# A mixing stage with another order of its split spectra, a later start of GpSimd's scaling and another operand order in the correction matmul

### What is the reference?

```python
# x: (32, 16, 256, 256) float32; layer 0 is a sample-dependent 3x3 convolution, layer 1 a Laplace neural operator
x = x + conv(group_norm(x))
alpha = fft2(group_norm(x))
A  = 1 / (omega1 - pole1)            # (256, i, k, m1)
Bm = 1 / (omega2 - pole2)            # (256, i, k, m2)
S  = einsum('ikpq,oikp,xikq->oxik', residue, A, Bm)
residue1 = einsum('biox,oxik->bkox', alpha, S)   # the stage that the change touches
x1 = ifft2(residue1).real
x  = x + x1 + x2                     # x2: the transient part, from the same A, Bm and residue
```

### Which lines change?

The float16 high and low parts (`HL`) get another layout: for each pair of spectrum columns the 32 samples follow each other with the two columns of the pair side by side, so that a read of the float32 spectrum takes two neighbouring values at a time and the float16 result is written contiguously. The matmuls of `products` then read the samples of one column with a step of two elements. The scale by H_SCALE leaves the split and goes into factors of earlier phases, and the low part becomes a plain subtraction. The two negations of a half become one instruction over both parts. `raw` on GpSimd waits for the spread copies of its half rather than for the low part. In `rest` the moving operand is read with eight neighbouring values at a time, and the result is written to PSUM with a step of 64 values, where it used to be read with a step and written contiguously.

```diff
--- before.py
+++ after.py
@@ -721,7 +721,7 @@
 
                         dve.wait_ge(r_done, n + 1)
                         dve.wait_ge(rr_stored, 16 * n + 16)
-                        dve.tensor_scalar(rr[:], psS[:, P:2 * P], 0.5 / PIX, None, ALU.mult).then_inc(rr_ok, 1)
+                        dve.tensor_scalar(rr[:], psS[:, P:2 * P], 0.5 / (PIX * H_SCALE), None, ALU.mult).then_inc(rr_ok, 1)
                 lk(ins)
                 sv = st[:].rearrange("p g h q (e v) -> p (g h) (q e) v", e=2)
                 cmv, sqv = (t.rearrange("p g h q -> p (g h) q") for t in (cm, sq))
@@ -756,7 +756,7 @@
                 lk(dve.tensor_tensor(sm[:, 6], sm[:, 6], sm[:, 5], ALU.add))
                 lk(dve.tensor_scalar(sm[:, 6], sm[:, 6], 0.5, None, ALU.mult))
                 lk(dve.reciprocal(r2[:], sm[:, 6]))
-                dve.tensor_scalar(r2[:], r2[:], back, None, ALU.mult).then_inc(scale_ok, 1)
+                dve.tensor_scalar(r2[:], r2[:], back, H_SCALE, ALU.mult, ALU.mult).then_inc(scale_ok, 1)
                 dve.tensor_copy(keep["std2"][:, bass.ds(n, 1), :], sm[:, 6:7])
                 for g in range(4, NG):
                     take_mean(g - 2)
@@ -1134,6 +1134,7 @@
             split(v(T32), most_x[:, 0].rearrange("p (a b o) -> p a b o", a=1, o=1).broadcast_to([P, C, P, 2]), v(T16[:, 0]), v(T16[:, 1]))
             link(dve.tensor_tensor(kv[:], keep["std2"][:], c_("keep8").rearrange("p (o g) -> p o g", o=1).broadcast_to([P, B, NG]), ALU.mult))
             link(dve.tensor_reduce(stdp[:], kv[:], AX.X, ALU.add))
+            link(dve.tensor_scalar(stdp[:], stdp[:], 1.0 / H_SCALE, None, ALU.mult))
 
         @block.scalar
         def _(act):
@@ -1175,7 +1176,7 @@
         mixing_tables(nc, io, keep, A16, T16, back, lift, stdp, same)
 
         D = [sb(f"D{r}", [P, B, P]) for r in range(4)]
-        high_low = [sb16(f"HL{r}", [P, 2, 2, 3, HEADS * B]) for r in range(2)]
+        high_low = [sb16(f"HL{r}", [P, 2, 2, 2, 2, HEADS * B]) for r in range(2)]
         Sc = [sb16(f"Sc{r}", [P, 2, 2 * UB, 32]) for r in range(2)]
         SB = [sb16(f"SB{r}", [P, 2, UB, P]) for r in range(2)]
         bd = [sb16(f"bd{r}", [P, 2, 2, C, P]) for r in range(2)]
@@ -1198,6 +1199,14 @@
             a = 64 * (u % 2) + 32 * x
             return D[2 * s + u // 2][:, :, a:a + 32]
 
+        def spectrum(g, s, u, x):
+
+            return half_block(g, s, u, x).rearrange("p n (k e) -> p k n e", e=2)
+
+        def pairs(t):
+
+            return t.rearrange("p q c m -> p (q c m)").rearrange("p (k n e) -> p k n e", n=B, e=2)
+
         def loaded(g, s):
             return 8 * g + 16 - 8 * s
 
@@ -1267,15 +1276,11 @@
             def low(g, s, u, x):
 
                 X = 2 * (NU * g + u) + x
-                v = half_block(g, s, u, x).rearrange("p n l -> p l n")
-                both = lambda part: high_low[x][:, part, :, 1:3].rearrange("p q c n -> p q (c n)")
-                turned = lambda part: high_low[x][:, part, :, 0]
-                sine = lambda part: high_low[x][:, part, :, 2]
+                hl = high_low[x]
                 dve.wait_ge(h_high, X + 1)
-                dve.scalar_tensor_tensor(out=both(1), in0=v, scalar=H_SCALE, in1=both(0), op0=ALU.mult, op1=ALU.subtract).then_inc(h_low, 1)
-                dve.tensor_scalar(turned(0), sine(0), -1.0, None, ALU.mult)
+                dve.tensor_tensor(pairs(hl[:, 1, 1]), spectrum(g, s, u, x), pairs(hl[:, 0, 1]), ALU.subtract).then_inc(h_low, 1)
                 dve.wait_ge(h_low, X + 1)
-                dve.tensor_scalar(turned(1), sine(1), -1.0, None, ALU.mult).then_inc(h_ok, 1)
+                dve.tensor_scalar(hl[:, :, 0, :, 0], hl[:, :, 1, :, 1], -1.0, None, ALU.mult).then_inc(h_ok, 1)
 
             def spread(U, u, x):
 
@@ -1332,8 +1337,7 @@
                 if u % 2 == 0 and x == 0:
                     act.wait_ge(d_in[2 * s + u // 2], loaded(g, s))
                 act.wait_ge(mixed, 4 * (NU * g + u) + 2 * x + 2)
-                act.activation(high_low[x][:, 0, :, 1:3].rearrange("p q c n -> p q (c n)"), half_block(g, s, u, x).rearrange("p n l -> p l n"), ACT.Identity,
-                               scale=H_SCALE).then_inc(h_high, 1)
+                act.activation(pairs(high_low[x][:, 0, 1]), spectrum(g, s, u, x), ACT.Identity).then_inc(h_high, 1)
 
             def columns(u, f, part):
 
@@ -1395,7 +1399,7 @@
 
             def raw(g, s, u, x):
 
-                pool.wait_ge(h_low, 2 * (NU * g + u) + x + 1)
+                pool.wait_ge(s_spread, 4 + 2 * (NU * g + u) + x + 1)
                 v = half_block(g, s, u, x)
                 pool.tensor_tensor(v, v, stdp[:].rearrange("p (n o) -> p n o", o=1).broadcast_to([P, B, 32]), ALU.mult).then_inc(raw_ok, 1)
 
@@ -1438,7 +1442,7 @@
                 for f in range(4):
                     m0 = 16 * (f // 2) + 8 * (f % 2)
                     pe.wait_ge(s_high, 4 * U + f + 1)
-                    pe.matmul(psG[:, f], minus_ident[:], Sc[u % 2][:, 0, :, m0:m0 + 8].rearrange("p n k -> p k n"),
+                    pe.matmul(psG[:, f].rearrange("p (k n) -> p n k", k=8), minus_ident[:], Sc[u % 2][:, 0, :, m0:m0 + 8],
                               start=False, stop=True, skip_group_check=True).then_inc(s_rest, 1)
 
             def products(g, s, u, x):
@@ -1451,18 +1455,19 @@
                 for f in (2 * x, 2 * x + 1):
                     pe.wait_ge(out_ok, 4 * U + f + 1)
                     acc = psX[:, f].rearrange("p (c b n) -> p c b n", c=2, b=HEADS)
-                    moving = [hl[:, r, f % 2].rearrange("p c (b n) -> p c b n", n=B) for r in range(2)]
+                    moving = [(hl[:, r, 1, f % 2], hl[:, r, :, f % 2, 0]) for r in range(2)]
+                    column = lambda m, b: m.rearrange("p c (k n e) -> p c k n e", n=B, e=2)[:, :, b // 2, :, b % 2]
                     for b in range(HEADS):
                         terms = ((0, 0), (0, 1), (1, 0))
                         if u == 0 and x == 0 and f == 0 and b == 0:
 
                             for q in range(2):
                                 for t, (p, r) in enumerate(terms):
-                                    pe.matmul(acc[:, q, 0], S[:, p, q], moving[r][:, 1 + q, 0], start=(t == 0), stop=(t == 2))
+                                    pe.matmul(acc[:, q, 0], S[:, p, q], column(moving[r][0], 0)[:, q], start=(t == 0), stop=(t == 2))
                             continue
                         for q in range(2):
                             for t, (p, r) in enumerate(terms):
-                                mm = pe.matmul(acc[:, :, b], S[:, p, 2 * (HEADS * (f % 2) + b) + q], moving[r][:, 1 - q:3 - q, b],
+                                mm = pe.matmul(acc[:, :, b], S[:, p, 2 * (HEADS * (f % 2) + b) + q], column(moving[r][q], b),
                                                start=(q + t == 0), stop=(q + t == 3))
                     mm.then_inc(mixed, 1)
```

### Where does the old version spend its time?

The page is one execution under the profiler, slowest core; times in us unless marked ns, Lnnn a source line. Parts: engine busy times, 40 slices in busy tenths (PEclk is TensorE's granted clock), DMA queues, the critical chain, the costliest instruction groups (busy, mean ns, idle before and its releaser), DMA issues. The chain is left out here.

```text
span 7910.2 us, 207487 instructions
## 1 busy us (share of the span) xinstructions
PE 6266.3 (79%) x84432; PEld 5313.3 (67%) x84432; DVE 6051.0 (76%) x12809; ACT 3653.4 (46%) x4761; POOL 1746.4 (22%) x675
## 2 busy tenths in 40 slices
PE   0028888888888888889068888888888499999999
PEld 0027777777777777778046666666666388888888
DVE  8957777777777777777999999999999755555555
ACT  0024444444444444444056666676667433333333
POOL 4612212222222222221033333333333100000000
PEclk9989999999999999999578888888888699999999
DMA  8845555555555555553023323323323356666665
GB/s 344 333 71 99 99 96 101 102 101 101 98 96 97 91 97 98 102 102 73 22 98 130 127 111 130 130 108 130 129 111 128 100 155 171 170 170 170 170 170 149
DMA packets 925195, 1004.85 MB, mean 127 GB/s; under 512 B 65070, under 2 KB 903342, under 8 KB 903470
## 3 DMA queue, kind: packets, MB, share of 16 engines
q1 hardware_dynamic: 924334, 992.40, 47.4%
HBM read 587.44 MB, written 404.82 MB: 125 GB/s over the span
## 5 line engine op out<-in xcount | busy, mean ns | idle before, releaser
L1465 PEld LDWEIGHTS psX<-HL,SB 128*128 128x128 f16 x24384 | 967.6, 111 | 492.8 <-issue 360.1
L844 PE MATMUL psV<-ws,X 128*128 128x96 f16 x24768 | 1107.7, 209 | 234.9 <-issue 121.8
L844 PEld LDWEIGHTS psV<-ws,X 128*128 128x128 f16 x24768 | 1096.9, 100 | 244.5 <-issue 127.7
L803 POOL TENSOR_TENSOR X<-raw_x,X 128x2048 f16<-128x2048 f32 x192 | 683.2, 3559 | 2518.0 <-ACT raw_x L922 2518.0
L1465 PE MATMUL psX<-HL,SB 128*128 128x64 f16 x24384 | 994.3, 213 | 268.9 <-DVE SB L1285 221.3
L1285 DVE COPY SB<-Sc 32x2048 f16<-32x2048 f16 x768 | 1047.9, 1364 | 8.6 <-ACT Sc L1352 1.6
L934 ACT ACTIVATE halves<-psV 128x480 f32<-128x480 f32 (+2 forms) x544 | 312.2, 574 | 1293.5 <-PE psV L844 842.2
L1400 POOL TENSOR_TENSOR D<-D,stdp 128x1024 f32<-128x1024 f32 x256 | 562.0, 2195 | 1373.8 <-DVE HL L1275 1373.8
L1335 ACT ACTIVATE HL<-D 128x1024 f16<-128x1024 f32 x256 | 518.0, 2024 | 734.5 <-PE psX L1465 598.5
L859 PE MATMUL psV<-const,U 128*128 128x128 f32 x4096 | 551.0, 297 | 142.1 <-DVE U L712 118.7
L859 PEld LDWEIGHTS psV<-const,U 128*128 128x128 f32 x4096 | 534.0, 212 | 182.5 <-DVE U L712 123.2
(11 more groups left out here) (278 smaller groups left out, 10296.3 us busy)
## 6 DMA issues: line engine op xcount, KB each, us to landing
raw_x<-in_x SPq DMA_DIRECT2D x1248, 128.0 KB, 5.0
x_in<-in_x SPq DMA_DIRECT2D x32, 4096.0 KB, 12.4
coef<-U SPq DMA_DIRECT2D x128, 1024.0 KB, 8.9
D<-coef SPq DMA_DIRECT2D x64, 2048.0 KB, 12.8
coef<-D SPq DMA_DIRECT2D x64, 2048.0 KB, 8.1
G<-coef SPq DMA_DIRECT2D x128, 1024.0 KB, 10.6
out<-O SPq DMA_DIRECT2D x128, 1024.0 KB, 4.5
raw_x<-in_x SPq DMA_DIRECT2D x160, 48.0 KB, 1.8
```

The costliest lines, as they stand in the source:

```text
L803: pool.tensor_tensor(Xs[1][:, j0:j1, 1:W + 1], raw_x[:, c % 2, 0:j1 - j0], Xs[0][:, j0:j1, 1:W + 1], ALU.subtract).then_inc(normed, 1)
L844: mm = pe.matmul(out[:, (j - j0) * NO:(j - j0 + 1) * NO], Xs[xr][:, j, h * P + dx:h * P + dx + P], ws[wr][:, dx], start=(t + dx == 0), sto ...
L1465: mm = pe.matmul(acc[:, :, b], S[:, p, 2 * (HEADS * (f % 2) + b) + q], moving[r][:, 1 - q:3 - q, b], start=(q + t == 0), stop=(q + t == 3))
```

### How fast was the old version?

| | us |
|---|---|
| median of three runs (7896.03 to 7911.0) | 7898.61 |
| the profiled execution, its own time | 7912.89 |
| span of its profile | 7910.2 |
| busy TensorE / VectorE / ScalarE / GpSimd | 6266.3 / 6051.0 / 3653.4 / 1746.4 |

### What did the forecast say?

VectorE bounds mixing: its busy step falls 5.0 us, from 16.8 to 11.8, with TensorE at 11.6; 1.8 us of waits make 13.5 us a step, 1,728 in all, about 498 less: 7,400 us, range 7,270 to 7,580.

### Did it help?

New time over old: 0.9484, so faster.

The changed kernel takes 7,495.20 us (median of 4 runs, 7,487.81 to 7,512.43) against 7,904.81 us for the kernel before: a ratio of 0.9484, 95% interval 0.9461 to 0.9507, or 410 us less. The mixing phase holds all of it: VectorE's last instruction there starts at 5,801 us where it started at 6,223, 422 us earlier, and the spans of the two profiles differ by as much (7,910.2 and 7,488.6 us). The next fence is the windows view of the changed kernel inside that phase; it answers to the earlier trace rows.

A forecast was written before the change was run, and what follows sets the result against it.

The forecast's parts named there:

- Copies free of GpSimd: VectorE's three spread copies of a half in mixing: holding GpSimd's scaling until they are through takes off 1.7 us a half.
- The low part: VectorE in mixing: reading pairs brings 1.94 us for 1024 values near 1.15, so 0.8 us off.
- a negation of the sine parts: VectorE in mixing: a scaling's block of it goes too, but GpSimd may still catch one in steps with a band.
- The correction matmul: TensorE in mixing: four matmuls a step, about 3.6 us, should cost about 1 us with neighbours read.
- TensorE's busy time of a step: Mixing: falls from 14.2 us to 11.6, as much as VectorE, with a clock that does not rise.
- The waits: Mixing: products and copies waiting for each other add 1.8 us a step, giving 13.5 us.
- The strongest other way: TensorE's products double their 7.8 us a step, reading every second value: about 8,150 us; chance of slower 0.05.

### Why was the prediction right in direction and range, and where its sum missed?

The forecast was 7,400 us, 498 us below the 7,898.6 us of the three runs then known; the measured time is 7,495 us, 410 us below the 7,904.8 us of four runs. The change is felt in the mixing phase, which takes 128 steps of 32 spectrum columns, each in two halves. The main cause of the gain is that GpSimd's scaling no longer runs, with the band build that can follow it, beside VectorE's spread copies (the copies of the coefficients into block-diagonal matrices). With GpSimd held back until the copies are through, and nothing else changed, the old kernel's time fell by 254 us (7,906.6 to 7,653.0), and with that alone undone in the changed kernel the time rose by 218 us (7,495.2 to 7,713.0). On top of the other two parts the pair layout, with all that it brings, adds 143 us and the correction matmul's operand order 57. Taken out of the changed kernel one at a time the three make 418 us, near the measured 410. They are not independent all the same: with the split spectra in their old layout the new operand order gained 15 us, which the intervals do not resolve.

**Copies free of GpSimd: right, and larger than forecast.** The forecast took 1.7 us off the three copies of a half by holding GpSimd back. They fell from 1,386 to 681 ns on average, 2.1 us a half or 4.2 us a step. The forecast read its price from a half with the scaling alone, where one copy of the three waits. Where a band build follows the scaling, as behind every second one in the kernel before (92 band builds for 184 scalings), two copies can wait: in one such half they took 2.40 and 2.33 us, and the three together 5.43. The Trainium skill's page "SBUF — State Buffer", section "Who interferes with whom", states that a VectorE instruction in a mode of two ports, which copies can enter, shares a pair of ports with GpSimd: the one that issues first has the pair for its whole instruction, and the other blocks. This case's trace agrees: three copies took 3.79 us beside the scaling, which lasted 2.09 us, and 2.07 us without it, and the one copy that waited took 2.40 us.

**The low part: this step of the prediction failed.** The low part is VectorE's instruction that writes the low float16 part of a half's spectrum. The prediction put it down from 1.94 us to 1.15 by reading neighbouring values, an estimate with no row behind it, and said that the scaling would now run beside the next finish (which adds the product to the spectrum) and low part, but charged nothing to the low part for that. Pairs do what was forecast: 1.20 us without GpSimd beside it. But the held scaling starts as the copies end, 1.28 us before the low part, and lasts 1.91 us. So the low part waits for the rest of it, and shows 1.71 us. Two runs price this: with the scaling cut to one sample of 32 the low part's median is 1.23 us and the kernel takes 7,353 us, 142 us less than the changed kernel and so more than the 95 us by which the forecast missed; with the hold alone in the old layout the low part rises from 1,939 to 2,417 ns. The hold gives back about 0.5 us a half here, 1.0 us in each of 128 steps. The same section of the Trainium skill's page "SBUF — State Buffer" states that a VectorE instruction with two SBUF inputs contends with a GpSimd instruction that reads SBUF. This case's trace agrees: the low part has two such inputs, and it ended 1.08 us after the scaling did.

**Smaller losses of the same kind.** The prediction allowed that GpSimd might still catch a negation of the sine parts. It does: the negation averages 1,035 ns against 427 with the scaling cut, so the two old negations, 286 and 714 ns, gave nothing. One of the four table copies of a group of four steps, which ran free before, now waits for the scaling and takes 2.00 us, so the mean of all rises from 287 to 710 ns. In all VectorE lost 3.85 busy us a step (16.8 to 12.95), not the 5.0 of the forecast, although the copies gave more than their share.

**The correction matmul: the read right, the write put at nothing.** Forecast were 3.6 us a step down to about 1, from reading neighbours; that the result would now be written with a step was charged nothing. The trace shows 1,030 ns a matmul down to 648 on average, or 3.59 to 1.88 us for a set of four at full clock. With the same reads but a contiguous write, four take 1.02 us, what the forecast said; the write with a step of 64 values takes the other 0.86. The Trainium skill's page "Advanced Engine Details and Errata", section "PSUM Cachelines", states that an access to PSUM that is not contiguous slows matmuls; that run agrees, with 391 against 648 ns. It cost this kernel little: the old operand order adds 57 us to the changed kernel, though the four matmuls take 1.71 us more (3.59 for 1.88) in each of 128 steps, 219 us.

TensorE's busy time of a step still came out near the forecast, 11.3 us (719 of 900) against 11.6, and that was luck: the forecast kept the granted clock as it was, and it rose from 0.83 to 0.93 in the stretch from 4,400 to 5,300 us. The products fell with it from 7.8 to 6.4 us a step (718.3 us in 92 steps, 541.4 in 85; 96 of them took 2.96 us where the granted clock was 1.00 and 5.23 where it was 0.51), which made up for the 0.9 us that the correction did not give. No run separates what the clock gave to the total.

**The waits: smaller than forecast.** The forecast added 1.8 us of waits a step. VectorE stands idle for 1.2 us of 14.1 (900 less 826 in 900 us). Half of it, 54.4 us in the 85 steps of a 1,200 us stretch, is one wait for the first product of a group. So VectorE's busy time came out 1.15 us above the forecast's 11.8 and its waits 0.6 below: the range held in part because the two errors go opposite ways.

**The strongest other way did not come.** It was that the products, the matmuls that now read every second value, take twice their time. But 96 of them take 3.01 us, as before (2.96), so that step of two elements costs nothing that the trace shows.

### What carries over to other kernels?

When an instruction of GpSimd is moved out of the way of one VectorE instruction, list what it will stand beside next and charge the overlap there: it is blocked time moved, not removed, unless it lands beside work that does not contend. A median taken alone and one taken beside GpSimd are two prices of the same instruction; compare like with like. Hold the price read from one place of the timeline against the mean of its group: three copies at a mean of 1,386 ns stood 2.1 us above the free 2.07, and the one place showed 1.7. A strided read that becomes a strided write keeps part of its cost, so price both sides of a reordered matmul.

### What did the runs show of the hardware that I had not expected?

TensorE stands still with no wait that the profile names, three times in a row, where the program goes round its loop of two groups (that it is the loop's turn is my inference from the distance). Timeline of TensorE in the changed kernel:

```profile
5140.47 0.72 PE L1436 MATMUL psG<-T,bd 128*128 128x64 f16 x19 [3.37 <-issue]
5143.26 4.29 PE L1436 MATMUL psG<-T,bd 128*128 128x64 f16 x77 [2.07 <-issue]
...
5151.19 2.42 PE L1470 MATMUL psX<-HL,SB 128*128 128x64 f16 x49 [1.88 <-issue]
```

The same picture stands near 5,026 us, 114 us or eight steps earlier, and near 5,253 us, 113 us later; the groups between them, near 5,085 and 5,212 us, have no stop above 0.5 us. In the kernel before three such stops stand 140 us apart (5,265 and 5,406 us), eight of its longer steps. VectorE's wait for the first product of a group follows it, 54.4 us in 1,200 us. These stops are 72.2 and 31.4 us in 1,200 us, before the coefficients and before the products. In the kernel before they are 52.0 and 19.0 us, with only 12.2 us of that wait behind them, since VectorE had other work to finish. What fills them was not tried.

The finish step on VectorE is also worth knowing: its two instructions in a half take 1.41 us beside the scaling, as without it. They read PSUM and, but for a column of factors, one tensor of SBUF, and GpSimd does not hold them.
